# Local attention in quarter-window query blocks, with the probabilities turned on VectorE and regrouped through DRAM

**Profiler page.** How to read it: one execution, slowest core, us unless ns; L and a number is a source line. 1 busy time by engine, 2 the same in 40 slices (tenths; PEclk the granted TensorE clock), 3 DMA queues, 4 the chain that set the end, 5 groups by cost and what they waited for, 6 DMA issues and landing times.

```text
span 723.5 us, 16674 instructions
## 1 busy us (share of the span) xinstructions
PE 682.9 (94%) x5792; PEld 546.4 (76%) x5792; DVE 484.8 (67%) x1041; ACT 406.2 (56%) x1488; POOL 258.2 (36%) x382
## 2 busy tenths in 40 slices
PE   4899999999999989999999999999899999999895
PEld 3677888887887666777777877788688788788674
DVE  6533333338888578877777777667778778877663
ACT  3354444442222466577667767767666766756751
POOL 2130000000000479767676767313545344333110
PEclk9999999999999999999999999999899999999999
DMA  8802000000000232233333333312656455545432
GB/s 252 323 1 65 1 0 0 0 0 0 0 0 1 59 90 60 78 90 78 95 83 86 83 84 86 86 38 74 194 175 197 154 171 168 159 143 166 132 108 67
DMA packets 66617, 65.97 MB, mean 91 GB/s; under 512 B 12368, under 2 KB 52400, under 8 KB 65904
## 3 DMA queue, kind: packets, MB, share of 16 engines
q1 hardware_dynamic: 60320, 45.90, 23.1%
q0 software_dynamic: 6224, 19.14, 7.5%
HBM read 29.50 MB, written 18.61 MB: 66 GB/s over the span
## 4 chain that ended last, share of the span: by engine, by line
PE 59%; POOL 10%; issue 9%; POOLq 8%; DVE 6%; ACT 4%; SPq 1%; DMA 1%; DVEq 1%; ACTq 0%
PE ps L833 10%; PE ps L845 9%; PE ps L1160 7%; PE ps L1094 6%; POOLq L649 6%; PE ps L1144 6%; PE ps L1135 6%; PE ps L820 4%; PE ps L814 4%; POOL early L641 3%; POOL stage L667 3%; ACT stage L1388 2%; POOLq L651 2%; POOL stage L648 2%; POOL early L660 2%
## 5 line engine op out<-in xcount | busy, mean ns | idle before, releaser
L1456 ACT ACTIVATE early<-ps,nmC 128x128 f32<-128x128 f32 (+1 forms) x224 | 77.7, 360 | 57.0 <-DVE nmC L1853 55.0
L641 POOL TENSOR_TENSOR early<-stage 128x512 f32<-128x512 f32 x64 | 86.5, 1373 | 54.9 <-DVE stage L1745 39.8
L1388 ACT ACTIVATE stage<-ps,nmB 128x128 f32<-128x128 f32 x256 | 90.2, 381 | 19.7 <-DVE nmB L1778 18.7
L845 PE MATMUL ps<-stage 128*128 128x128 f32 (+2 forms) x448 | 86.1, 321 | 1.2 <-DVE stage L1639 1.2
L833 PE MATMUL ps<-stage,early 128*128 128x128 f32 (+2 forms) x448 | 87.0, 323 | 0.0
L833 PEld LDWEIGHTS ps<-stage,early 128*128 128x128 f32 x448 | 65.9, 193 | 24.5 <-issue 15.5
L845 PEld LDWEIGHTS ps<-stage 128*128 128x128 f32 x448 | 65.5, 191 | 12.1 <-issue 1.9
L1634 DVE COPY stage<-ps 128x512 f32<-128x512 f32 x32 | 22.1, 692 | 70.5 <-PE ps L820 70.1
L1333 ACT ACTIVATE stage<-ps 128x512 f32<-128x512 f32 x64 | 31.4, 491 | 65.2 <-PE ps L833 65.2
L1395 ACT ACTIVATE stage<-ps 128x512 f32<-128x512 f32 x64 | 35.3, 595 | 49.7 <-PE ps L1004 49.7
L603 POOL COPY gscr<-early 128x128 f32 (+1 forms) x8 | 2.4, 295 | 169.3 <-PE ps L814 169.2
(11 more groups left out here) (217 smaller groups left out, 1492.2 us busy)
## 6 DMA issues: line engine op xcount, KB each, us to landing
early<-early SPq DMA_DIRECT2D x256, 64.0 KB, 2.0
early<-prows SPq DMA_DIRECT2D x128, 64.0 KB, 2.1
prows<-stage POOLq DMA_DIRECT2D x24, 256.0 KB, 2.6
prows<-early POOLq DMA_DIRECT2D x24, 256.0 KB, 2.6
cos<-prows SPq DMA_DIRECT2D x64, 64.0 KB, 2.3
krows<-stage POOLq DMA_DIRECT2D x8, 320.0 KB, 2.7
stage<-krows SPq DMA_DIRECT2D x32, 80.0 KB, 2.4
x<-in_x SPq DMA_DIRECT2D x4, 256.0 KB, 3.8
```

Of the source, the lines that this page charges most:

```text
L641: pool.tensor_tensor(to, a, b, (ALU.subtract, ALU.add)[f]).then_inc(rot_in, 1)
L845: t = pe.matmul(ps[:, b, q0:q1], vN[:, b % 2, m, :], simA[:, b % 2, s, at:at + q1 - q0], start=False, stop=False, skip_group_check=True)
L1388: t = act.activation(pB[:, u % 2, at, :], ps[:, 4 + h, i * P:(i + 1) * P], ACT.Exp, bias=nmB[:, u % 2, at:at + 1], accum_out=rsB[:, u % 2, ...
L1456: act.activation(pC[:, n % 2, hg, 0:m], ps[:, 5 + k, hg * P:hg * P + m], ACT.Exp, bias=nmC[:, k, hg:hg + 1], accum_out=rsC[:, k, hg:hg + 1])
```

**Timings so far.**

| | before |
|---|---|
| median of 3 runs | 722.92 us (721.14 to 722.95) |
| the profiled execution: span | 723.5 us |
| TensorE busy (matmul) | 682.9 us, 94% |
| TensorE weight loads | 546.4 us, 76% |
| VectorE busy | 484.8 us, 67% |
| ScalarE busy | 406.2 us, 56% |
| GpSimd busy | 258.2 us, 36% |
| DMA, mean over the span | 91 GB/s |

**Computes.**

```python
# 16 heads of 64; windows of 64 rows; a query sees itself and at most 64 rows back
q, k, v = (xn @ w_qkv.T).split(3)             # per head
q = q * cos + rotate_half(q) * sin
k = k * cos + rotate_half(k) * sin
allow = (kpos >= 0) & (kpos <= qpos) & (qpos - kpos <= 64)   # keys: this window and the one before
sim = where(allow, (q @ k.T) * 64**-0.5, NEG)
attn = softmax(sim)
out = attn @ v                                # all heads, then
local = out @ w_lo.T
```

**Modification.** The diff below is cut to its core. Scores are now computed for 32 queries by the 96 keys that they can see (SPAN), on tiles of 64 rows by 32 columns, so a unit has 32 score matmuls of 96 columns where it had 16 of 128, and 8 mask matmuls of 384 columns where it had 4 of 512. (The program's matmul on float32 appears in the trace as two records.) The exponentials, maxima and scalings run over 96 keys instead of 128. The eight TensorE transposes and the two ScalarE copies behind them are gone; VectorE turns 32x32 blocks of the probabilities in two instructions per unit, one DMA saves the turned tile to DRAM and six DMAs read it back, regrouped by key. ScalarE scales the first head's probabilities, VectorE the second's. The mixing runs two units behind the scores, and the values are computed one unit behind. One DMA now places q and k together, so a unit has four placing DMAs where it had eight. What lies outside this cut: the mask is tabulated for the new layout, tiles are laid over others (the input x is overwritten and read again later), and GpSimd clears pads once.

```diff
+SPAN = W + Q
+THIRDS = SPAN // Q
+QK_BLOCK = 2 * N + W
...
+        tB = [routing[:].rearrange("p a b -> p (a b)")[:, 0:THIRDS * NW * Q].rearrange("p (k n q) -> p k n q", k=THIRDS, q=Q),
+              window_tile[:].rearrange("p (k n q) -> p k n q", k=THIRDS, q=Q)]
...
-            def place(j, qk, a):
-
-                sp.wait_ge(rot_in, 2 * (2 * j + qk + 1))
+            def place(j, a):
+
+                sp.wait_ge(rot_in, 4 * (j + 1))
+                if j >= 2:
+                    for h in range(2):
+                        sp.wait_ge(sim_out[h], 2 * (j - 2) + a + 1)
+                block = QK_BLOCK * (2 * (j % 2) + a)
                 for f in range(2):
                     for h in range(2):
                         at, to = W * a + DH // 2 * h, DH * h + DH // 2 * f
-                        sp.dma_start(qkT[to:to + DH // 2, j % 2, qk, a, :],
-                                     rot[at:at + DH // 2, qk, f, :]).then_inc(qk_placed[qk][a], 16)
-
-            for j in range(NG):
-                if j >= 2:
-                    for h in range(2):
-                        sp.wait_ge(sim_out[h], 4 * (j - 1))
-                for qk, a in ((0, 0), (1, 0), (0, 1), (1, 1)) if j == 0 else ((0, 0), (0, 1), (1, 0), (1, 1)):
-                    place(j, qk, a)
+                        both = qkB[to:to + DH // 2, block:block + 2 * (N + W)].rearrange("p (k x) -> p k x", k=2)
+                        sp.dma_start(both[:, :, 0:N], rot[j % 2][at:at + DH // 2, :, f, :]).then_inc(qk_placed[j % 2][a], 16)
+
+            def save_b(u):
+
+                sp.wait_ge(b_turned, u + 1)
+                at_least(sp, b_placed[u % 2], TURNED * (u // 2))
+                sp.dma_start(brows[u % 2], tB[u % 2].rearrange("p k n q -> p (k n q)")).then_inc(b_saved[u % 2], 16)
+
+            def place_b(u):
+
+                if u == 0:
+                    sp.wait_ge(w_in, W_NULL + 1)
+                    sp.wait_ge(pv_done, B)
+                sp.wait_ge(b_saved[u % 2], 16 * (u // 2 + 1))
+                at_least(sp, ax_out, 2 * (u - 1))
+                row, third = THIRDS * NW * Q, NW * Q
+                for at in range(P // Q):
+                    for first, n in ((0, min(THIRDS, P // Q - at)), (P // Q - at, THIRDS + at - P // Q)):
+                        if n <= 0:
+                            continue
+                        sub = (at + first) % (P // Q)
+                        source = bass.AP(tensor=brows.tensor, offset=row * (P * (u % 2) + Q * sub) + third * (THIRDS - 1 - first),
+                                         ap=[[row, Q], [Q * row - third, n], [1, third]])
+                        sp.dma_start(pTB[Q * at:Q * (at + 1), u % 2, sub:sub + n].rearrange("p s n q -> p s (n q)"),
+                                     source).then_inc(b_placed[u % 2], 16)
+
+            place(0, 0)
+            place(0, 1)
+            for n in range(NU + 1):
+                if n > 0:
+                    save_b(n - 1)
+                if n // 2 + 1 < NG:
+                    place(n // 2 + 1, n % 2)
+                if n > 0:
+                    place_b(n - 1)
+                if n == B + 8:
+                    sp.wait_ge(keys0_saved, 16)
+                    keys_first(XT0[:].rearrange("p h b c -> p h (b c)"), k0rows, 4, xt0_placed)
...
             for u in range(NU):
-                if u + 1 < NU:
-                    shifted(u + 1)
                 if u + 4 < NU:
                     add(u + 4)
+                if u > 0:
+                    shifted(u - 1)
...
             def b_values(u):
 
                 b, p = divmod(u, PAIRS)
-                if u == 0:
-                    pe.wait_ge(sT_in, UNITS - 1)
-                if u >= 2:
-                    pe.wait_ge(pT_in, 2 * (u - 1))
+                at_least(pe, vB_in, u)
...
             def b_scores(u):
-                for h, odd in ((0, 0), (1, 1), (0, 1), (1, 0)):
-                    rows = slice(DH * h, DH * (h + 1))
-                    pe.matmul(ps[W * odd:W * (odd + 1), 4 + h, :], identb[rows, rows],
-                              (windowb if odd == h else windowx)[rows, :], start=True, stop=True)
+                for sub in range(P // Q):
+                    for h in range(2):
+                        rows = slice(DH * h, DH * (h + 1))
+                        own_rows = slice(DH * h + Q * (sub % 2), DH * h + Q * (sub % 2 + 1))
+                        pe.matmul(ps[Q * sub:Q * (sub + 1), 4 + h, 0:BLK * SPAN], identb[rows, own_rows],
+                                  (windowb if sub // 2 == h else windowx)[rows, :], start=True, stop=True)
...
-                qT, flat = qkT[:, j % 2, 0, a, :], qkT[:, j % 2, 1, a, :]
-                kT = flat.rearrange("p (r i t) -> p r i t", r=2, t=W)
+                pe.wait_ge(qk_placed[j % 2][a], PLACED * (j // 2 + 1))
+                block = QK_BLOCK * (2 * (j % 2) + a)
+                qT, kT = qkB[:, block:block + N], qkB[:, block + N:block + QK_BLOCK]
                 for i in range(BLK):
-                    for h, odd in ((0, 0), (1, 1), (0, 1), (1, 0)):
-                        rows = slice(DH * h, DH * (h + 1))
-                        w = 2 * i + odd
-                        if odd or i == 0:
-                            keys = kT[rows, :, i, :]
-                        else:
-                            keys = flat[rows, W * i:W * (i + 4)].rearrange("p (c t) -> p c t", t=W)[:, 0:4:3, :]
-                        to = ps[W * odd:W * (odd + 1), 4 + h, i * P:(i + 1) * P]
-                        t = pe.matmul(to.rearrange("p (c t) -> p c t", t=W), qT[rows, W * w:W * (w + 1)], keys,
-                                      start=False, stop=True, skip_group_check=True)
-                        if i == BLK - 1:
-                            t.then_inc(sim_out[h], 1)
-
-            def b_turn_probs(u):
-                pe.wait_ge(vB_in, min(u + 2, NU))
-                if u > 0:
-                    pe.wait_ge(pT_in, 2 * u)
-                for h in range(2):
-                    pe.wait_ge(norm_in, 2 * u + h + 1)
-                    for i in range(BLK):
-                        t = pe.transpose(ps[:, 2 + h, i * P:(i + 1) * P], pB[:, u % 2, BLK * h + i, :], ident[:])
-                    t.then_inc(pT_out, 1)
+                    for sub in range(P // Q):
+                        at = i * P + Q * sub
+                        for h in range(2):
+                            rows = slice(DH * h, DH * (h + 1))
+                            t = pe.matmul(ps[Q * sub:Q * (sub + 1), 4 + h, i * SPAN:(i + 1) * SPAN], qT[rows, at:at + Q],
+                                          kT[rows, at:at + SPAN], start=False, stop=True, skip_group_check=True)
+                            if i == BLK - 1 and sub == P // Q - 1:
+                                t.then_inc(sim_out[h], 1)
 
             def b_mix(u):
 
-                pe.wait_ge(pT_in, 2 * (u + 1))
+                pe.wait_ge(b_placed[u % 2], TURNED * (u // 2 + 1))
...
+                            to = ps[rows, 6, W * w:W * (w + 1)].rearrange("p (s q) -> p s q", q=Q)
+                            t = pe.matmul(to, (vB if odd else vS)[:, u % 2, i, rows],
+                                          pTB[:, u % 2, 2 * odd:2 * odd + 2, BLK * h + i, :], start=True, stop=True)
...
             for u in range(NU):
                 b_scores(u)
-                if u > 0:
-                    b_turn_probs(u - 1)
-                if u > 1:
-                    b_out(u - 2)
-                if u > 0:
-                    b_mix(u - 1)
-                if u + 1 < NU:
-                    b_values(u + 1)
                 if u + 4 < NU:
                     b_project(u + 4)
                 elif u + 2 >= NU:
                     at = 2 * (u + 2 - NU)
                     pick_queries(at)
                     pick_queries(at + 1)
+                if u > 2:
+                    b_out(u - 3)
+                if u > 0:
+                    b_values(u - 1)
+                if u > 1:
+                    b_mix(u - 2)
             end = NU - 1
-            pe.wait_ge(exp_in, 2 * NU)
+            b_out(end - 2)
+            b_values(end)
...
-            b_turn_probs(end)
-            b_out(end - 1)
+            pe.wait_ge(exp_in, 2 * NU)
             pe.wait_ge(qsel_in, B)
             nulls()
             expand(0, 0)
             expand(0, 1)
+            b_mix(end - 1)
             turn_nulls()
             expand(0, 2)
             expand(0, 3)
-            b_mix(end)
+            b_out(end - 1)
             for s in range(4, 8):
                 expand(0, s)
+            b_mix(end)
             b_out(end)
...
-            def b_probs(u):
-                for h in range(2):
-                    act.wait_ge(pT_out, 2 * u + h + 1)
-                    act.activation(pTB[:, BLK * h:BLK * (h + 1)], ps[:, 2 + h].rearrange("p (i n) -> p i n", n=P),
-                                   ACT.Copy).then_inc(pT_in, 1)
+            def b_scaled(u):
+                act.wait_ge(recip_in, u + 1)
```

(183 more changed lines are left out.)

4 lines of the change are left out of this document (removed).

**Estimate beforehand.** TensorE was taken to set stage B's period, at about 6.0 us a unit, 6.4 us with coupled loops: 20 us gained, about 5 us given back at the ends, 723 - 15 = 708 us, 8 in 10 between 692 and 727 us.

**Outcome.** The kernel needs nearly the same time, 0.45% more.

| | before | after |
|---|---|---|
| median of 19 runs | 721.86 us (717.18 to 725.38) | 724.27 us (722.65 to 729.62) |
| the profiled execution: span | 723.5 us | 722.3 us |
| TensorE busy | 682.9 us, 94% | 649.0 us, 90% |
| VectorE busy | 484.8 us, 67% | 491.6 us, 68% |
| ScalarE busy | 406.2 us, 56% | 401.9 us, 56% |

The ratio of the times is 1.0045, 95% interval 1.0027 to 1.0062: slower by about half a per cent, where 708 us was forecast. The two profiled spans stand the other way round, but each is one execution (a span is some 2 us shorter than the timed run: the 722.3 us were timed at 724.14 us); the medians decide.

A forecast was written before the change was run, and what follows sets the result against it.

The forecast's parts named there:

- TensorE, forecast at 6.0 us a unit: Stage B: without transposes (1.0 of 7.02 us), with a cheaper mask and scores at 1.0 us, TensorE needs about 6.0 us a unit.
- the doubtful term: Time of 64 score records on TensorE: 1.0 us likeliest, 0.7 us if streaming counts, 2 us if each costs 30 ns.
- VectorE, forecast at 5.8 us a unit: VectorE's 5.44 us a unit loses about 0.8 us (shorter maxima, one scaling gone), gains two transposes of about 0.58 us each.
- SyncE's queue: 4 placings at 0.59 us, one save at about 0.6, 6 reads at 0.43: 5.5 us, about 6 us with the save's landing.
- Loops that wait for each other: Coupled loops in stage B wait for each other, so the period was taken as 6.4 us: 32 x 0.62 = 20 us gained.
- The ends: Filling and draining a pipeline one unit deeper, and stage C's later start, give back about 5 us.
- The named way to a slower kernel: Scores take 2.05 us, TensorE 7.0 us, SyncE's issues 7.2 us; with the ends 734 us. Chance of any slower result 0.18.

**Why the prediction was wrong.**

The changed kernel is slower, 724.27 against 721.86 us, ratio 1.0045 (1.0027 to 1.0062), where 708 us was forecast. The main cause is the number of DMA issues on SyncE's queue, which takes them one after the other. The change brings eleven a unit where there were eight, and they fill the whole period of 7.13 us; that this is also the period which TensorE's work had set before is a coincidence. With the six regrouping reads made one, of nearly the same bytes, the kernel took 702.16 us; with the six kept and their bytes cut to an eighth it took 725.6 us. So it is their number, not their volume. A chain of waits through VectorE was ruled out as well: with one of its instructions of 1.65 us left out, the kernel took 721.88 us.

- **TensorE, forecast at 6.0 us a unit: right.** With neither save nor reads the period was 6.09 us and the kernel took 697.36 us. The transposes went, and the doubtful term held: 64 score records on 64x32 tiles took 0.97 us (350.97 to 351.94), 32 on 64x64 tiles had taken 1.04. The last of them takes 0.24 us, so 64 records start within about 0.73 us, 12 ns apart on average. The Trainium skill ("TensorE: Matmul & The Clock Gate", section "Wait — 56ns, not 53.3ns?") says that start-to-start never drops below about 25 ns. That doesn't hold for this stream over eight disjoint tiles, and the measurement decides. The same page, in "Why this matters for your kernels", says that small matmuls put on distinct tiles run concurrently, with starts at most 4 ns apart. The trace agrees for the start of the stream, where the first eight records start 3 to 5 ns apart; of the later gaps three are 40 to 58 ns, and none of the others is over 19.
- **VectorE, forecast at 5.8 us a unit: near, but partly by luck.** It was busy 156.82 of 195 us, 5.73 us a unit. The two turnings took 0.56 us each, against 0.58 estimated. The saving was put too low: of the two scalings, 0.89 us each on average before, one was left, and it takes 0.56 us when undisturbed; with the maxima (0.68 to 0.54 us each, two a unit) that is 1.5 us saved and not 0.8. But the scaling that stayed took 1.34 us on average (1.65 median), because in most units it started just behind GpSimd's additions (shown below), and that filled the difference. Leaving it out changed the time by 2.4 us, so it costs little here.
- **SyncE's queue, forecast at "5.5 us, with the save's landing in the chain: about 6 us": this is the step that failed.** It was 7.1 us, and so the queue, which the forecast put no higher than TensorE, set the period. The prices of an ordinary issue were about right (0.37 + 4 x 0.59 + 6 x 0.43 = 5.3 us; only the save had been put higher, at 0.6), but a sum of medians leaves out two things. Between issues there is a gap of about 0.06 us for the wait or the step to the next: all gaps under 0.2 us, summed over 265 to 460 us, make 17.5 us, 0.64 us a unit. And about one issue in eleven takes over 0.9 us: 27 of the 301 in that stretch, 23.5 us above an ordinary half microsecond, 0.86 us a unit. Together 5.3 + 0.64 + 0.86 = 6.8 us; measured directly, the summed issues (173.1 us) and gaps are 190.6 of 195 us. The row that was quoted for the old placings had the warning in it: minimum, median and maximum were 507, 591 and 1939 ns.
- **Loops that wait for each other, forecast to lift 6.0 to 6.4 us: not borne out by the changed kernel, whose period the queue set.** Only with the six reads made one was the period 6.37 us. Without save and reads it was 6.09.
- **The ends, forecast to cost 5 us: about half.** The first scores start 1.4 us sooner (250.5 against 251.9 us). From the start of the last score record of stage B to the first scores of stage C it is 20.8 us instead of 17.3. TensorE does more there, 18.9 us of work in 20.5 (472.9 to 493.4 us) against 16.9 in 17.0 (474.1 to 491.1 us), since one unit more is still in the pipeline, and it stands idle twice for 0.7 us until ScalarE has moved a mixed row; the trace shows no wait of TensorE for the reads in this part. The net of 2.1 to 2.3 us, with the period unchanged, is the size of the 2.4 us by which the medians differ. The two profiled executions differ by other parts of the run too, so this last link was read from one trace of each and not tested.
- **The named way to a slower kernel, 734 us:** it had SyncE's eleven issues slowed to 7.2 us by DMA traffic, and score records at 32 ns each whatever their tile. The first came near (7.1 us), but hardly by the traffic: with the reads cut to an eighth of their bytes the period was still 7.01 us. The second did not come.

Where the clock comes in: TensorE had a mean granted clock of 0.97 between 265 and 460 us against 1.00 before, so it ran at its lower level, 1.2 GHz, for part of the time, and its large projections took 652 ns on average between 265 and 470 us (592 at the least, 1222 at the most) instead of 593 (between 300 and 400 us before). In the changed kernel the mixing waited 30.8 us for reads between 265 and 460 us, and before the change nothing kept it waiting for over 2.9 us in all there; that the clock fell for this reason is likely, and no run tested it. With the queue as the limit, any cost of it is not visible in these runs.

**What to carry to other kernels.**

A queue that issues DMAs is an engine like the others: count its instructions per unit, price them at the mean (not the median) with their gaps, and compare that with the period before moving work to it. Slack that waits show (48.9 of 195 us here) is quickly gone: three more issues a unit, with one of them slow now and then, used it up. When TensorE ends up waiting for a DMA, cut the bytes in one run and the number of issues in another; here the first gave nothing (725.6 us) and the second 3% (702.16 us).

**What the runs showed of the hardware.**

The slow issues. Between 265 and 460 us, 27 of the changed kernel's 301 DMA issues on SyncE took 0.9 to 2.0 us instead of 0.4 to 0.6, 19 of them reads. With an eighth of the bytes it was 26 of 307, so the traffic doesn't make them. Before the change it was 13 of 216, with the six reads made one 10 of 180, and without save and reads 3 of 119. Here is one in the chain of waits of the changed kernel, the fourth placing (start us, length us, what):

```profile
305.26 0.60 SPq L552
305.87 0.04 issue
305.91 1.37 SPq L552
```

They fall together with the transfers of one of the two instruction queues (q8): 26 of the 27 slow issues have one starting within 1 us ahead of them or during them, but only 45 of all 301 issues do. Transfers, MB and share of this queue in the 195 us, before, changed, and without save and reads:

```profile
q8 instruction: 21, 0.34, 0.8%
```

```profile
q8 instruction: 26, 0.43, 1.0%
```

```profile
q8 instruction: 30, 0.49, 1.1%
```

Its bytes don't follow SyncE's issues (216, 301 and 119 in these kernels). They follow TensorE's matmuls and weight loads, of which the busy rows count 5180, 6681 and 7639: 64 to 66 bytes for each, as an estimate from these numbers. So what q8 loads is in all likelihood TensorE's instructions and not the queue's own code, and a slow issue on SyncE is nearly always one that meets such a load. Without save and reads the loads are no fewer, and only 3 issues are slow; there the queue often stands waiting. Why an issue on SyncE takes longer then is open, and no run changed the loads on purpose.

VectorE's scaling of 128x384 from memory to memory took 1.65 us (median) in the changed kernel and 0.56 us without save and reads. As far as these traces show, what decides is which engine starts first. In the changed kernel GpSimd's addition is mostly 0.02 to 0.09 us ahead, and VectorE's instruction then takes 1.6 to 1.7 us:

```profile
350.60 2.82 POOL L688 TENSOR_TENSOR early<-stage 128x512 f32<-128x512 f32 x2 [4.31 <-issue]
350.62 1.67 DVE L1827 TENSOR_TENSOR stage<-stage,riB 128x384 f32<-128x384 f32 x1
```

Without save and reads VectorE is mostly 0.1 us or more ahead, and takes its 0.56 us although the additions overlap it:

```profile
350.15 0.56 DVE L1810 TENSOR_TENSOR stage<-stage,riB 128x384 f32<-128x384 f32 x1
350.29 2.83 POOL L672 TENSOR_TENSOR x<-stage 128x512 f32<-128x512 f32 x2
```

In the four changed kernels that have this scaling, 58 of its 128 executions took over 1 us; all of these started during one of GpSimd's additions, and none of the other 70 did. A factor of three by a shift of 0.2 us is worth looking for wherever both engines work in the same stretch; here it was off the path.
